# A graph kernel's setup: three one-hot buffers, fewer one-hots beside the sums, index lists in four pieces

## The edit

The one-hots get a third set of buffers, in `u_sb`; the spill's one-hots, which lay there, move to `x_sb`, so that the load of `x` waits for them (`spill_summed`) and they wait for the columns to be stored. `hots_upto` counts a fold round twice and a round of sums once, from round 15 on. The index arithmetic is done in four pieces, in rounds 7 to 10.

```diff
-INDEX_FROM = 3
-INDEX_PARTS = 8
+INDEX_FROM = 7
+INDEX_PARTS = 4
+HOT_BUFS = 3
...
-    hot_hi = carve(2, HB, NB + SPAN)
-    hot_hw = carve(2, HB, NB + SPAN)
-    hot_dst = carve(2, HB, QUART)
+    hot_lo = [two_lo[:, 0], two_lo[:, 1]]
+    hot_hi, hot_hw, hot_dst = ([carve(HB, n), carve(HB, n)] for n in (NB + SPAN, NB + SPAN, QUART))
...
+    spill_hot = [x_sb[:, at:at + 8 * P].rearrange("p (i e) -> p i e", e=P) for at in range(0, SPILL * 8 * P, 8 * P)]
+    third = 2 * FOLD_ROW
+    for hot, n in ((hot_lo, P), (hot_hi, NB + SPAN), (hot_hw, NB + SPAN), (hot_dst, QUART)):
+        hot.append(u_sb[:, third:third + HB * n].rearrange("p (t c) -> p t c", c=n))
+        third += HB * n
...
+    HOT_ROOM = [sum(2 if ROUND_OF[z][0] >= SUM_CHUNKS else 1 for z in range(HOT_FROM, rnd + 1)) for rnd in range(ROUNDS)]
+
     def hots_upto(rnd):
-        part = max(0, rnd + 1 - HOT_FROM) * HOT_WORK[-1] // (ROUNDS - HOT_FROM)
+        part = HOT_ROOM[rnd] * HOT_WORK[-1] // HOT_ROOM[-1]
         return sum(1 for z in HOT_WORK if z <= part)
...
         sp.wait_ge(cols_stored, 16 * PIECES)
+        sp.wait_ge(spill_summed, 2)
         sp.dma_start(x_sb[:, 0:(NB - 1) * D].rearrange("p (j f) -> p j f", f=D), x[0:(NB - 1) * P, :].rearrange("(j p) f -> p j f", p=P)).then_inc(x_loaded, 16)
...
-                if n >= 2:
-                    act.wait_ge(hots_used, n - 1)
+                if n >= HOT_BUFS:
+                    act.wait_ge(hots_used, n + 1 - HOT_BUFS)
...
         def hots(n):
-            if n >= 2:
-                dve.wait_ge(hots_used, n - 1)
+            if n >= HOT_BUFS:
+                dve.wait_ge(hots_used, n + 1 - HOT_BUFS)
...
         def place_spill():
             dve.wait_ge(spill_summed, 1)
+            dve.wait_ge(cols_stored, 16 * PIECES)
```

More of the change, by code:

```diff
@@ L1276, in fast @@
     deg_sums = compared[:, 0:4 * NB]
-    hot_lo = carve(2, HB, P)
-    reach_at = hot_lo.rearrange("p a t c -> p (a t c)")
+    two_lo = carve(2, HB, P)
+    reach_at = two_lo.rearrange("p a t c -> p (a t c)")
     reach_i = reach_at[:, 0:REACH_ROW + REACH].bitcast(I32)
@@ L1309, in fast @@
     FOLD_ROW = STREAMS * FOLD_LOAD * REACH
-    HOTS_AT = 2 * FOLD_ROW
-    spill_hot = [u_sb[:, at:at + 8 * P].rearrange("p (i e) -> p i e", e=P) for at in range(HOTS_AT, HOTS_AT + SPILL * 8 * P, 8 * P)]
-    assert HOTS_AT + SPILL * 8 * P <= NB * D
+    spill_hot = [x_sb[:, at:at + 8 * P].rearrange("p (i e) -> p i e", e=P) for at in range(0, SPILL * 8 * P, 8 * P)]
[3 more added lines that the diff above has]
+        third += HB * n
+    assert third <= NB * D and HOT_BUFS == 3
     fold_in = [u_sb[:, at:at + FOLD_ROW].rearrange("p (t e) -> p t e", e=REACH) for at in (0, FOLD_ROW)]
@@ L1901, in setup_act @@
                 act.wait_ge(hots_made, n + 1)
-                if n >= 2:
-                    act.wait_ge(hots_used, n - 1)
+                if n >= HOT_BUFS:
+                    act.wait_ge(hots_used, n + 1 - HOT_BUFS)
                 for t in range(HB):
                     col = hot_tile(n, t)
-                    last = nc.scalar.activation(hot_hw[:, n % 2, t, :], hot_hi[:, n % 2, t, :], ACT.Copy, scale=w_tab[:, col:col + 1])
+                    last = nc.scalar.activation(hot_hw[n % HOT_BUFS][:, t, :], hot_hi[n % HOT_BUFS][:, t, :], ACT.Copy, scale=w_tab[:, col:col + 1])
                 last.then_inc(hots_scaled, 1)
@@ L2240, in is_digit @@
                 return v.tensor_tensor(to, iota_ps[:, 0:size].unsqueeze(1).broadcast_to([P, HB, size]), digit[:, at].unsqueeze(2).broadcast_to([P, HB, size]), ALU.is_equal)
[L2241 to L2244, removed]
+            is_digit(hot_hi[n % HOT_BUFS][:, :, 0:NB], src_hi, NB)
+            is_digit(hot_hi[n % HOT_BUFS][:, :, NB:NB + SPAN], dst_step, SPAN)
+            is_digit(hot_lo[n % HOT_BUFS], src_lo, P)
+            is_digit(hot_dst[n % HOT_BUFS], dst_lo, QUART).then_inc(hots_made, 1)
             if n in COL_BATCHES:
@@ L2262, in make_frame @@
                     dve.wait_ge(cols_used, k + s - 1)
-                v.tensor_tensor(col_hot[:, (k + s) % 2, 0:m, :], hot_hi[:, n % 2, t + s, 0:NB].unsqueeze(1).broadcast_to([P, m, NB]),
+                v.tensor_tensor(col_hot[:, (k + s) % 2, 0:m, :], hot_hi[n % HOT_BUFS][:, t + s, 0:NB].unsqueeze(1).broadcast_to([P, m, NB]),
                                 mask[:, s, lo:hi].unsqueeze(2).broadcast_to([P, m, NB]), ALU.mult).then_inc(cols_made, 1)
@@ L2746, in setup_pe @@
                     for d0, d1, part in frame_parts(f, lo, hi):
-                        last = mm(part, hot_lo[:, n % 2, t, :], col_hot[:, k % 2, d0 - lo:d1 - lo, :].rearrange("p d h -> p (d h)"), start=False, stop=k % FRAME == FRAME - 1, skip_group_check=True)
+                        last = mm(part, hot_lo[n % HOT_BUFS][:, t, :], col_hot[:, k % 2, d0 - lo:d1 - lo, :].rearrange("p d h -> p (d h)"), start=False, stop=k % FRAME == FRAME - 1, skip_group_check=True)
                     last.then_inc(cols_used, 1)
@@ L2750, in setup_pe @@
             for t in range(HB):
-                mm(banks[:, 4, 0:NB], hot_lo[:, n % 2, t, :], hot_hw[:, n % 2, t, 0:NB], start=False, stop=end and t == HB - 1, skip_group_check=True)
+                mm(banks[:, 4, 0:NB], hot_lo[n % HOT_BUFS][:, t, :], hot_hw[n % HOT_BUFS][:, t, 0:NB], start=False, stop=end and t == HB - 1, skip_group_check=True)
             for t in range(HB):
@@ L2754, in setup_pe @@
                 at = t % 4 * QUART
-                last = mm(banks[at:at + QUART, 5, s0:s0 + SPAN], hot_dst[:, n % 2, t, :], hot_hw[:, n % 2, t, NB:NB + SPAN],
+                last = mm(banks[at:at + QUART, 5, s0:s0 + SPAN], hot_dst[n % HOT_BUFS][:, t, :], hot_hw[n % HOT_BUFS][:, t, NB:NB + SPAN],
                           start=False, stop=end, tile_position=(0, at), skip_group_check=True)
```

## What the kernel has to compute

```python
x = layernorm(x + L0(x, edge_weight, src, dst))        # ten steps of weighted message passing
x = layernorm(x + L1(x, edge_attr, [src, dst], ...))   # one layer of edge attention

# L0
deg_out = segment_sum(w, s, n); deg_in = segment_sum(w, d, n)       # with self loops, w = 1
wn = w * rsqrt(deg_out)[s] * rsqrt(deg_in)[d]
for _ in range(10):
    h = 0.9 * segment_sum(h[s] * wn[:, None], d, n) + 0.1 * feat
```

## Baseline

| what | before |
|---|---|
| time, median of 3 runs | 9511.62 us |
| the profiled execution | 9508.99 us, span 9507.1 us |
| setup: first to last scatter of the rounds | 44.9 to 1456.9 us |
| first load of the matrix for the steps | 1496.5 us |
| POOL scatters L1819 | x948, busy 923.9 us, mean 975 ns |
| ACT scaling L1906 | x1568, busy 446.1 us, mean 367 ns |
| PE sums of degrees L2751 | x3136, busy 689.1 us, mean 409 ns |
| DVE one-hots L2240 | x784, busy 495.8 us, mean 697 ns |

### Profiler output for the unedited kernel

How to read it: one execution, slowest core, us unless ns; L and a number is a source line. 1 busy time by engine, 2 the same in 40 slices (tenths; PEclk the granted TensorE clock), 3 DMA queues, 4 the chain that set the end, 5 groups by cost and what they waited for, 6 DMA issues and landing times.

```text
span 9507.1 us, 146733 instructions
## 1 busy us (share of the span) xinstructions
PE 8091.3 (85%) x50733; PEld 4285.0 (45%) x50733; DVE 4523.8 (48%) x12788; ACT 5553.8 (58%) x7291; POOL 6904.3 (73%) x7452
## 2 busy tenths in 40 slices
PE   3776767999999999999999999999999766666666
PEld 3754763333333333333333333333333465656655
DVE  7677684333333333333333333333333555566666
ACT  1421436888787887878878888788888411111111
POOL 6765665777777777777777777777777577777776
PEclk5567558999999999999999999999999667776776
DMA  9944157999999999999999999999999555555554
GB/s 355 372 138 54 39 115 251 356 343 349 344 339 344 333 350 344 342 344 332 351 345 341 345 332 351 343 339 347 330 342 341 154 146 146 143 145 146 143 144 122
DMA packets 1550654, 2576.41 MB, mean 271 GB/s; under 512 B 838922, under 2 KB 911149, under 8 KB 1549904
## 3 DMA queue, kind: packets, MB, share of 16 engines
q1 hardware_dynamic: 976912, 2208.84, 64.9%
q0 software_dynamic: 231328, 257.72, 10.2%
q10 hardware_dynamic: 341664, 100.36, 5.2%
HBM read 2333.77 MB, written 232.35 MB: 270 GB/s over the span
## 4 chain that ended last, share of the span: by engine, by line
POOL 48%; PE 21%; issue 16%; DVE 8%; DMA 4%; ACT 1%; ACTq 1%; DVEq 0%; SPq 0%; POOLq 0%
POOL arena L1850 33%; POOL arena L1866 16%; PE banks L2783 15%; DVE arena L2240 3%; PE banks L2751 2%; DMA arena<-node_rows,src_idx 2%; ACT arena L1906 1%; PE banks L2845 1%; PE banks L2747 1%; DVE arena L2354 1%; DVE arena L2357 1%; ACTq L1883 1%; PE banks L2838 1%; DMA dense<-x_sb 0%; DVE x_sb L2277 0%
## 5 line engine op out<-in xcount | busy, mean ns | idle before, releaser
L1930 ACT ACTIVATE arena<-arena 128x1024 f32<-128x1024 f32 x4900 | 4761.9, 1044 | 1146.7 <-DMA arena<-dense 1101.8
L1850 POOL DMA_INDIRECT arena<-node_rows,src_idx x4528 | 4279.8, 945 | 1411.8 <-issue 1380.3
L2783 PE MATMUL banks<-arena 128*64 128x512 f32 x12000 | 2667.1, 595 | 0.1
L2783 PE MATMUL banks<-arena,u_sb 128*64 128x512 f32 x11760 | 2609.6, 595 | 40.5 <-ACT arena L1930 40.4
L1866 POOL DMA_INDIRECT arena<-kv_rows,src_idx x1563 | 1485.2, 950 | 545.0 <-issue 476.2
L2783 PEld LDWEIGHTS banks<-arena 128*64 128x64 f32 x12000 | 881.4, 138 | 1457.8 <-issue 1380.6
L2783 PEld LDWEIGHTS banks<-arena,u_sb 128*64 128x64 f32 x11760 | 856.8, 138 | 1473.3 <-issue 1385.9
L1819 POOL DMA_INDIRECT dense<-arena x948 | 923.9, 975 | 501.7 <-issue 290.5
L2484 DVE TENSOR_SCALAR arena<-banks,step_rel,w_tab 128x64 f32<-128x64 f32 x4538 | 1213.4, 336 | 116.6 <-DVE arena L2495 87.8
L2556 DVE MEMSET arena<- 128x128 f32 x510 | 83.9, 165 | 2007.0 <-PE banks L2838 2007.0
L2012 ACT ACTIVATE banks<-arena 128x64 f32<-128x64 f32 x196 | 44.6, 228 | 1673.6 <-DVEq L2640 1673.6
(11 more groups left out here) (324 smaller groups left out, 5386.7 us busy)
## 6 DMA issues: line engine op xcount, KB each, us to landing
arena<-dense SPq DMA_DIRECT2D x3490, 512.0 KB
dense<-blank SPq DMA_DIRECT2D x8, 13056.0 KB, 88.6
arena<-in_dst_dram SPq DMA_DIRECT2D x195, 512.0 KB
arena<-node_rows,src_idx POOLq DMA_INDIRECT x4528
arena<-in_edge_attr_dram SPq DMA_DIRECT2D x195, 256.0 KB, 3.1
dense<-blank SPq DMA_DIRECT2D x1, 45200.0 KB, 168.8
u_sb<-key_rows ACTq DMA_DIRECT2D x144, 200.0 KB
arena<-q_rows SPq DMA_DIRECT2D x784, 32.0 KB
```

Of the source, the lines that this page charges most:

```text
L1850: gp.indirect_dma_start(out=rows_in[:, n % ROWS, s, :], out_offset=None, in_=rows, in_offset=bass.IndirectOffsetOnAxis(ap=idx.bitcast(U32) ...
L1930: nc.scalar.activation(planes[:, q % PLANES, half, :], ring[:, n % SLOTS, :], ACT.Relu, scale=-1.0 if half else 1.0).then_inc(planes_act, 1)
L2783: done = mm(banks[h * D:(h + 1) * D, sum_slot(k, g), :], u, rows[:, h * 512:(h + 1) * 512], start=first, stop=last, tile_position=(0, h * ...
```

## Forecast, written ahead of the run

The prediction took the later of VectorE's line (one-hots, index lists) and GpSimd's (scatters) to end the setup, the only part changed. Savings of 12 + 21 + 5, near 38 us, gave 9,474 us, range 9,440 to 9,502.

## On the chip

Change in run time: -0.97%.

| | before | after |
|---|---|---|
| time, median of 4 runs each | 9510.89 us (9508.49 to 9516.22) | 9420.71 us (9412.17 to 9424.90) |
| the profiled execution | 9508.99 us, span 9507.1 us | 9412.17 us, span 9409.2 us |
| first one-hots | 128.2 us | 117.6 us |
| column batches (first L2263, last L2277; after L2269, L2283) | 571.9 to 924.0 us | 492.8 to 843.9 us |
| sums on VectorE (L2370; after L2377) | 1225.3 to 1445.5 us | 1159.3 to 1357.1 us |

The kernel is faster: the ratio of after to before is 0.9903, interval 0.9886 to 0.992, some 90 us. The two profiled spans differ by 97.9 us, and the first load of the matrix, with which the steps begin, comes 94.3 us earlier. So the setup has practically all of it.

A forecast was written before the change was run, and what follows sets the result against it.

The forecast's parts named there:

- the sum for the fold rounds: Fold rounds: some 60 us saved against some 75 us added, so folds end at about the old time, perhaps 10 us later.
- the 17 batches moved in: Fold rounds: about 17 more batches of one-hots at near 4.5 us each, some 75 us added.
- the buffer's term: Fold rounds: a third one-hot buffer saves about 0.45 us per batch, some 60 us over roughly 138 plain batches.
- one gap of 4.99 us: Fold rounds on TensorE: with two buffers, a gap of 4.99 us before two batches run back to back.
- the shift: Rounds of sums: some 1.16 batches per load in place of 2.12, bringing VectorE's end about 43 us forward over 18 loads.
- a load of sums on VectorE: Rounds of sums: a load of two rounds on VectorE falls from 10.99 us to near 8.6 us.
- which line ends the setup: End of setup: the later of VectorE's and GpSimd's lines ends it; the sums become GpSimd's, about 12 us shorter.
- The 21.3 us that GpSimd waited for the spill's list at the end: End of setup: GpSimd's wait of 21.3 us for the last of VectorE's lists goes.
- 1.28 us for a scatter: GpSimd in the sums: a scatter with its gap takes 1.28 us, so eight want 10.3 us.
- the 12 us it gave the sums: Rounds of sums: with GpSimd unable to follow VectorE all the way, the sums get about 12 us shorter.
- Its earlier waits: GpSimd's waits for VectorE's lists before the end: they shrink a little, 5 us in the sum.
- The 8 us that four pieces in place of eight: Index arithmetic: four larger pieces save some 8 us of fixed cost and reach GpSimd's early lists sooner.

## Review

### Why the prediction was wrong

The forecast was 9474 us with 9440 to 9502 as its range; measured were 9420.71 us, 90 us under before and more than twice the 38 us forecast. The main cause of the gain is the third buffer: alone it took the kernel to 0.9917 of before (0.9901 to 0.9934), with the ten steps, which begin with the first load of the matrix, starting 79.4 us earlier of the 94.3 us of the whole change.

**The step that failed: the sum for the fold rounds.** The prediction gave the third buffer about 0.45 us for each plain batch, some 60 us over 138 of them, set 75 us for the 17 batches moved in against it, and so let the folds end at about their old time, perhaps 10 us later. They ended 66 us earlier: the first round of sums went from 1225.3 to 1159.3 us. Both terms were mis-sized. The stretches from the first one-hots to the columns and from the columns to the first sum, taken together, hold all plain batches of the fold rounds:

| kernel | plain batches | us | us a batch | TensorE busy, us | TensorE idle, us |
|---|---|---|---|---|---|
| before | 137 | 745.0 | 5.44 | 546.0 | 199.0 |
| three buffers alone | 137 | 656.7 | 4.79 | 529.2 | 127.5 |
| three buffers and four index pieces | 137 | 649.6 | 4.74 | 532.7 | 116.9 |
| the whole change | 155 | 690.6 | 4.46 | 574.3 | 116.3 |
| fewer one-hots in the sums alone, two buffers | 155 | 818.1 | 5.28 | 607.3 | 210.8 |

(before: 128.2 to 571.9 and 924.0 to 1225.3 us; the others likewise. Idle is the stretch less TensorE's busy time.) The third buffer saved 88 us, not 60: 0.64 us a batch, not 0.45. The 18 batches that were moved in (the forecast had 17) cost 73 us with two buffers, near the 75 us forecast, but only 41 us (690.6 less 649.6) behind a third buffer: 2.3 us each. So the two terms, taken as +15 us together, were -47 us. Of the 88 us, 71.5 are TensorE's idle time; at most the other 16.9, by which its busy time fell, can be its clock.

**Why the buffer's term was too small.** The prediction gives its 0.45 us a batch as an expectation, beside one gap of 4.99 us before a pair of batches, and has no term for what VectorE does for the folds between two batches. In one turn of a load with six batches, TensorE stood idle 0.98 us twice for the turn of the buffers and 3.39 us behind the folds, 29.5 us in all; with three buffers 0.50 us was left, 24.5 us in all. Of the 5 us saved in this turn, about 2 are the turn of the buffers and 2.9 the folds; over all plain batches the saving is less, 3.9 us for six. The gap of 4.99 us on which the estimate leaned came behind 6.94 us in which ScalarE issued loads of keys, and is not the gap of this turn. That the folds are in the path was shown by making one of their steps, of 1.82 us, run twice: with two buffers the sums began 59.8 us later.

**Why the moved batches were cheap.** The price is steady: two further pairs of kernels with three buffers, spread evenly or with the shift, differ by 38 us (647.1 and 685.4) and 40 us (652.1 and 692.5). What it is made of is not. At the lower level of its clock a batch takes TensorE 3.99 us, 18 of them 72 us. In the pair of the table TensorE's busy time rose by only 41.6 us, with more products at the upper level, and its idle time stayed (116.9 and 116.3 us); in the two further pairs busy time rose by 75 and 66 us and idle time fell by 37 and 26 us. So neither filled idle time nor the clock alone explains it. The price lies near the 2.54 us that VectorE spends on the one-hots of a batch, which would make VectorE's line the one that sets it; that is a conjecture, and the cause stays open.

**What the third buffer does not do.** With the whole change, three buffers and all, running the same step twice cost nearly as much, 57.3 us at the start of the sums: TensorE's gap behind the folds grew from 0.50 to 2.30 us. The buffer had hidden the folds just as long as they are.

**Right: a load of sums on VectorE, and which line ends the setup.** A load of two rounds of sums was to fall from 10.99 to about 8.6 us; it fell to 8.50 us. Over the whole stretch, though, the sums took 22.4 us less (220.2 to 197.8), not 43, in part because VectorE now waited for loads there: with the load of `x` back in its old place they took 35.7 us less (184.5). The 21.3 us that GpSimd waited for the spill's list at the end went, as said, and GpSimd's line now ends the setup; the way from the last scatter to the first load of the matrix became 29.3 us shorter (39.6 to 10.3). A small slip: the prediction's 1.28 us for a scatter is 1.30 by its own two figures, which takes about 1 us from the 12 us it gave the sums.

**The shift was worth nothing.** The prediction had 43 us back in VectorE's sums for it, of which GpSimd would let 12 us through. Alone with two buffers the shift, which takes one-hots out of the rounds of sums into those of folds, made the kernel slower, 1.0033 of before (1.0021 to 1.0046). Taken out of the whole change it left the time where it was (0.9894 of before, 0.9878 to 0.9911, against 0.9903 with it, 0.9886 to 0.9920), and the steps began 9 us earlier without it: it put the start of the sums back by 38.7 us and shortened them by 25.5 us.

**Also mis-sized: GpSimd.** Its earlier waits were to shrink by some 5 us beside the sums' 12; its waits for lists fell by 79 us, from 208.0 to 129.2, because the lists are made by the line that the third buffer sped up: with three buffers alone they were 117.2 us. With that the last scatter came 65 us earlier.

**Missed: the load of x.** To make room for the third buffer the change moves the spill's one-hots, and with them the load of x, from 940 to 1201 us, into the rounds of sums. There VectorE waited 38.7 us for the sums' loads, 4.6 us before. The prediction did not speak of it. With the load put back to its old place the steps began 18 us earlier and these waits were 24.9 us; moved alone, in the kernel before, it brought the time to 1.0014 of before (1.0005 to 1.0023).

**Open: the index pieces.** The 8 us that four pieces in place of eight were to save of fixed cost show as 9 to 11 us in the one profile of the kernel with four pieces alone, but not in its times (ratio 1.0000, 0.9990 to 1.0009). On top of three buffers they brought the first load of the matrix forward by 24 us (1417.1 to 1393.1); why more than 11 was not tried. A fourth one-hot buffer was not tried either: `u_sb`, where the third lies, has no room for it.

The Trainium skill, in "Perfetto Trace Analysis", section Optimization Strategy, says that the same gap repeating on the engine that should be saturated can mean too few buffers. This trace agrees: in the turn shown, TensorE's 0.98 and 3.39 us went to none and 0.50 us with one more buffer.

### What to carry to other kernels

Where several engines hand a ring of buffers round, price a turn with everything that the first engine does between two batches, not with the batches alone: look at a whole period of the loop, with the idle time before each batch, and measure what one more buffer hides. Here it hid 2.9 us of a gap of 3.39 us, and then 1.82 us of further work lengthened the gap by 1.80 us. Price every part of a change that is made to find room as well, here a load that moved 260 us into a stretch where others needed the transfers. And where a change has several parts, take each out of the whole one: one of these three carried most (79 of 94 us), and one was worth nothing.

### What the hardware showed that was not expected

**TensorE's clock.** In the kernel with the whole change whose folds ran one step twice, 16 products took 3.73 us at 1007.95 us and 2.03 us from 1011.86 us on; those at 1027.30 us took 2.55 us, in which the clock fell, and those at 1036.61 us 3.74 us. These are its two levels, 1.2 and 2.4 GHz. From 997.59 us up to the rise TensorE had been busy but for one gap of 2.30 us; before the fall it had gaps of 1.58 and 1.82 us. Between the columns and the sums the mean granted clock was 0.51 of full speed before (930 to 1225 us, PE busy 220.86 us) and 0.58 after (850 to 1159 us, PE busy 266.09 us). A faster clock did little for the time here: two kernels with three buffers and an even spread, which differ in when `x` is loaded, had TensorE busy 532.7 and 509.8 us in the stretches with plain batches, and these stretches took 649.6 and 647.1 us; what shorter products gave back became idle time.

**Issuing a load while the transfers are full.** The issue of one key load of the sums on ScalarE's queue has a median of 0.57 us after the change, and the longest, 3.67 us, began at 1199.19 us, about 1 us before the load of x was issued; in the kernel before the longest was 7.21 us, at 1243.43 us, with no load of x near. In both places the 16 DMA engines were nearly full: in the kernel after two queues took 58.2% and 26.6% of their time between 1195 and 1262 us, and in the kernel before their share was full between 1240 and 1255 us. So long issues go with full transfers and are not the load of x's alone. With the load of x moved alone in the kernel before, ScalarE's idle time behind its own issues rose from 39.7 to 53.2 us in the sums, and VectorE's waits for one-hot buffers from 14.2 to 27.2 us. The Trainium skill, in "DMA: Bandwidth & Descriptors", section Issuing engines are not separate DMA queues, says that transfers of all issuing engines run on the same 16 DMA engines and interleave. The trace agrees: in that stretch ScalarE's queue with the loads of the sums and SyncE's with the load of x shared the 16 engines, and VectorE waited 13.34 and 11.54 us for loads that ScalarE had issued.
